# Router products made wide, gated sums turned, and the opening stage reordered in a two-layer transformer kernel

### What does this kernel compute?

```python
def _L1_ffn_ref(x, w1, w3, w2, wr):
    B, S, D = x.shape
    xr = x.reshape(-1, D)                                   # 2048 x 256
    route_probs = jax.nn.softmax(xr @ wr.T, axis=-1)        # 2048 x 8
    routes_k, indices_k = jax.lax.top_k(route_probs, 2)
    gates = routes_k / jnp.sum(routes_k, axis=-1, keepdims=True)
    h = jax.nn.silu(xr @ w1.T)
    h = jax.nn.silu(h @ w3.T)
    h = h @ w2.T
    out = jnp.zeros_like(xr)
    for k in range(2):
        out = out.at[indices_k[:, k]].add(gates[:, k:k + 1] * h)   # rows 0..7 only
    return out.reshape(B, S, D)
```

### What was edited?

Last stage: for each chunk of 512 tokens, the router product now has the router weights stationary (16 columns, high and low side by side, against the high part of the activations; 8 columns against the low part) and streams 512 tokens. ScalarE copies the 16 x 512 result to SBUF, and a small f32 product for each tile with a 16 x 8 matrix of two stacked identities turns it back and adds the two halves. The gated sums have the activations stationary (two blocks of 128 columns) and the 8 gate columns streamed, so that the sum comes out with features on partitions; the copy and two transposes behind it are gone. The order of work on TensorE, ScalarE and VectorE is new, and the early dummy Exp on ScalarE is gone. First stage: ScalarE takes the first root and two thirds of the weights' high parts before the lambda exponentials, VectorE copies the scale column earlier, TensorE's dummy products are spread otherwise (19, 5, 2 in place of 6, 16, 4), and the stores of chunks 2 and 3 carry two 128-row blocks each.

```diff
@@ first stage
-                    for j in range(NQ):
-                        sp.wait_ge(qk_lo_ok, NQ * c + j + 1)
-                        sp.wait_ge(qk_hi_ok, NQ * c + j + 1)
-                        for part, src in ((0, qk_hi), (1, qk_lo)):
-                            sp.dma_start(q_dram[part, b, P * j:P * (j + 1), t0:t0 + d.CH],
-                                         as_f32(src[:, c % 2, j, :])).then_inc(qk_out[c % 2], 16)
+                    wide = 1 if c < d.S // d.CH else 2
+                    for j in range(0, NQ, wide):
+                        for part, src, ok in ((0, qk_hi, qk_hi_ok), (1, qk_lo, qk_lo_ok)):
+                            sp.wait_ge(ok, NQ * c + j + wide)
+                            dst = q_dram[part, b, P * j:P * (j + wide), t0:t0 + d.CH]
+                            sp.dma_start(dst.rearrange("(j p) t -> p j t", p=P),
+                                         as_f32(src[:, c % 2, j:j + wide, :])).then_inc(qk_out[c % 2], 16)
+                            stored[c % 2] += 16
@@ VectorE
                 low(0)
+                dve.wait_ge(col_ok, 1)
+                nc.vector.tensor_copy(qs[:, 0:1], ps_v[:, 0, 0, 0:1]).then_inc(qs_ok, 1)
                 low_w(1)
                 var(1)
                 low_w(2)
-                dve.wait_ge(col_ok, 1)
-                nc.vector.tensor_copy(qs[:, 0:1], ps_v[:, 0, 0, 0:1]).then_inc(qs_ok, 1)
@@ ScalarE
+                norm_root(nc, act, w[0], 1)
+                act.wait_ge(w_in, 16)
+                high_w(0)
+                high_w(1)
                 act.wait_ge(dots, 1)
                 nc.scalar.activation(lam[0:1, 2:4], ps_v[0:1, 1, 1, 0:2], ACT.Exp).then_inc(exps, 1)
-                norm_root(nc, act, w[0], 1)
-                act.wait_ge(w_in, 16)
-                for part in range(3):
-                    high_w(part)
                 high(0)
+                high_w(2)
@@ TensorE
-                keep_busy(6)
+                keep_busy(19)
...
-                keep_busy(WARM)
+                keep_busy(5)
                 turn(0)
...
-                keep_busy(4)
+                keep_busy(2)
@@ last stage, VectorE
+                nc.vector.tensor_tensor(fold[:], ident[0:2 * NE, 0:NE], ident[0:2 * NE, NE:2 * NE], ALU.add)\
+                    .then_inc(fold_ok, 1)
+                low_h(0)
                 last_low()
-                dve.wait_ge(l_ps, d.NC)
+                low_h(1)
+                dve.wait_ge(l_ps, 1)
...
                 shares()
-                low_h(0)
                 places()
-                low_h(1)
+                low_h(2)
                 gates()
-                for c in range(2, d.NC):
-                    low_h(c)
+                low_h(3)
                 dve.wait_ge(a_ps, 1)
-                nc.vector.tensor_copy(acc[:], ps_a[0:NE, 0:d.E]).then_inc(acc_ok, 1)
+                nc.vector.tensor_copy(acc_t[:].rearrange("p k e -> p (k e)"), ps_a[:, 0:d.KT * NE]).then_inc(acc_ok, 1)
                 dve.wait_ge(a_ps, 2)
-                nc.vector.tensor_copy(acc_t[:].rearrange("p k e -> p (k e)"),
-                                      ps_l[:].rearrange("p t e -> p (t e)")[:, 0:d.KT * NE]).then_inc(acc_ok, 1)
@@ last stage, ScalarE
+                def routed(c):
+                    act.wait_ge(r_ps, c + 1)
+                    nc.scalar.activation(logits[:, c, :], route_bank(c), ACT.Copy).then_inc(r_ok, 1)
...
+                norm_root(nc, act, w, 1)
                 layer1(0)
-                for c in range(d.NC):
-                    if c + 1 < d.NC:
-                        layer1(c + 1)
-                    layer2(c)
+                for c in range(LAST):
+                    routed(c)
+                last_high()
+                layer1(1)
+                routed(LAST)
+                act.wait_ge(lmax_ok, 1)
+                nc.scalar.activation(ex[:], lg[:], ACT.Exp).then_inc(ex_ok, 1)
+                layer2(0)
+                layer1(2)
+                layer2(1)
+                layer1(3)
+                layer2(2)
+                layer2(3)
@@ last stage, TensorE
                 def route(c):
...
+                    x = [[turned_rows(d, keep, i, k, c * d.CH, d.CH) for k in range(d.KT)] for i in range(2)]
+                    both, high = route_bank(c), route_bank(c)[0:NE]
+                    nc.tensor.matmul(both, wr[:, 0].rearrange("p i e -> p (i e)"), x[0][0], start=True, stop=False)
+                    nc.tensor.matmul(high, wr[:, 0, 0, :], x[1][0], start=False, stop=False)
+                    nc.tensor.matmul(high, wr[:, 1, 0, :], x[1][1], start=False, stop=False)
+                    nc.tensor.matmul(both, wr[:, 1].rearrange("p i e -> p (i e)"), x[0][1], start=False, stop=True)\
+                        .then_inc(r_ps, 1)
+
+                def fold_rows(c):
+                    pe.wait_ge(r_ok, c + 1)
                     for j in range(TPC):
+                        ins = nc.tensor.matmul(ps_l[:, TPC * c + j, :], logits[:, c, j * P:(j + 1) * P], fold[:],
+                                               start=True, stop=True)
+                    return ins
...
                 def add_up(c):
                     pe.wait_ge(g_ok, 1)
                     pe.wait_ge(h2_ok, HALVES * (c + 1))
                     for j in range(TPC):
                         t = TPC * c + j
-                        ins = nc.tensor.matmul(ps_a[0:NE, 0:d.E], gate[:, t, :], h2[:, t, :], start=t == 0,
-                                               stop=t == d.NT - 1)
+                        for k in range(d.KT):
+                            ins = nc.tensor.matmul(ps_a[:, k * NE:(k + 1) * NE], h2[:, t, k * P:(k + 1) * P],
+                                                   gate[:, t, :], start=t == 0 and k == 0,
+                                                   stop=t == d.NT - 1 and k == d.KT - 1)
...
-                wide = itertools.chain(layer1_terms(0), layer1_terms(1))
+                layer1(0)
                 for c in range(LAST):
                     route(c)
                 turn_last()
+                layer1(1)
+                pe.wait_ge(fold_ok, 1)
+                for c in range(LAST):
+                    fold_rows(c)
                 route(LAST)
-                for c in range(d.NC):
-                    if 2 <= c + 1 < d.NC:
-                        layer1(c + 1)
-                    layer2(c)
-                    if c:
-                        add_up(c - 1)
-                add_up(d.NC - 1)
+                layer1(2)
+                fold_rows(LAST).then_inc(l_ps, 1)
+                layer2(0)
+                layer1(3)
+                layer2(1)
+                layer2(2)
+                for c in range(d.NC - 2):
+                    add_up(c)
+                layer2(3)
+                for c in (d.NC - 2, d.NC - 1):
+                    add_up(c)
```

More of the change, by code:

```diff
@@ L191, in stage_qkv @@
             st.sem(n) for n in ("dots", "exps", "row_1", "row_ok", "col_ok", "qs_ok"))
-        WARM = 16
         xn_ok, xt_ps, hi_ok, lo_ok = (st.sem(n) for n in ("xn_ok", "xt_ps", "hi_ok", "lo_ok"))
         qk_ps, qk_hi_ok, qk_lo_ok = (st.sem(n) for n in ("qk_ps", "qk_hi_ok", "qk_lo_ok"))
-        qk_out = scratch["qk_out"]
+        qk_out, stored = scratch["qk_out"], scratch["stored"]
         v_ps, v_ok, pad_ok = (st.sem(n) for n in ("v_ps", "v_ok", "pad_ok"))
@@ L581, in _ @@
                 for i in range(2):
-                    sp.wait_ge(scratch["qk_out"][i], 16 * (2 * d.E // P) * d.NC)
+                    sp.wait_ge(scratch["qk_out"][i], scratch["stored"][i])
                 for i, name in enumerate(("W_syn", "W_out")):
@@ L1891, in __init__ @@
         self.w2t = sb("w2t", [P, d.KT * d.E], F32)
-        self.wr_hi = sb("wr_hi", [P, d.KT * ne])
-        self.wr_lo = sb("wr_lo", [P, d.KT * ne])
+        self.wr = sb("wr", [P, d.KT, 2, ne])
         self.last_stats = sb("last_stats", [P, d.TPC, 6], F32)
@@ L2052, in weights_low @@
                         dve.wait_ge(rt_h, 3)
-                        nc.vector.tensor_tensor(rw.wr_lo[:], ps_f[:, 1, 0:d.KT * NE], as_f32(rw.wr_hi[:]),
-                                                ALU.subtract).then_inc(rt_l, 1)
+                        nc.vector.tensor_tensor(rw.wr[:, :, 1, :],
+                                                ps_f[:, 1, 0:d.KT * NE].rearrange("p (k e) -> p k e", e=NE),
+                                                as_f32(rw.wr[:, :, 0, :]), ALU.subtract).then_inc(rt_l, 1)
                 for n in range(NI):
@@ L2114, in _ @@
                         act.wait_ge(rt_ps, 4)
-                        nc.scalar.activation(rw.wr_hi[:], ps_f[:, 1, 0:d.KT * NE], ACT.Copy).then_inc(rt_h, 1)
+                        nc.scalar.activation(rw.wr[:, :, 0, :],
+                                             ps_f[:, 1, 0:d.KT * NE].rearrange("p (k e) -> p k e", e=NE),
+                                             ACT.Copy).then_inc(rt_h, 1)
                         nc.scalar.activation(rw.w2t[:], ps_f[:, 0, :], ACT.Copy).then_inc(rt_2, 1)
```

(66 more changed lines are left out.)

### What does the profiler show before the change?

How to read it: one execution, slowest core, us unless ns; L and a number is a source line. 1 busy time by engine, 2 the same in 40 slices (tenths; PEclk the granted TensorE clock), 3 DMA queues, 4 the chain that set the end, 5 groups by cost and what they waited for, 6 DMA issues and landing times. The chain is left out here.

```text
span 1211.0 us, 18514 instructions
## 1 busy us (share of the span) xinstructions
PE 1093.7 (90%) x7094; PEld 757.6 (63%) x7094; DVE 904.9 (75%) x1697; ACT 621.9 (51%) x1091; POOL 215.8 (18%) x176
## 2 busy tenths in 40 slices
PE   8889999999999988787767989999996999999978
PEld 7723333333333436676656768888885889898866
DVE  6688999999999634589888986555554878897832
ACT  3327788787887764776631233333334333433323
POOL 1306300000000002000034221000002644744300
PEclk9969999999999999888988999999998999999989
DMA  4863033033120000000000021011001000000010
GB/s 154 250 154 53 3 54 54 11 45 54 26 31 2 2 1 31 1 1 1 18 1 1 1 92 35 18 36 35 18 1 61 1 1 1 1 1 1 1 66 5
DMA packets 25418, 40.02 MB, mean 33 GB/s; under 512 B 3688, under 2 KB 12912, under 8 KB 25328
## 3 DMA queue, kind: packets, MB, share of 16 engines
q1 hardware_dynamic: 24752, 38.82, 13.3%
q10 hardware_dynamic: 576, 0.00, 0.0%
HBM read 28.06 MB, written 10.49 MB: 32 GB/s over the span
## 5 line engine op out<-in xcount | busy, mean ns | idle before, releaser
L769 DVE TENSOR_REDUCE att_mx<-att_ps_m 128x2 f32<-128x1024 f32 x256 | 310.9, 1225 | 24.6 <-PE att_ps_m L635 21.0
L746 ACT ACTIVATE att_prob<-att_ps_s 128x512 f32<-128x512 f32 x512 | 278.2, 596 | 89.6 <-PE att_ps_s L685 77.7
L701 PE MATMUL att_ps_o<-att_prob,v_rows 128*32 128x256 f32 (+1 forms) x1920 | 159.3, 405 | 0.0
L1979 POOL TENSOR_TENSOR qry_prod<-qry_qr,lin_ksum 128x512 f32<-128x512 f32 x64 | 92.9, 1452 | 303.0 <-ACT qry_qr L2100 288.9
L685 PE MATMUL att_ps_s<-qst,kst 50*128 50x512 f32 x512 | 128.0, 496 | 11.0 <-ACT att_prob L746 10.4
L685 PEld LDWEIGHTS att_ps_s<-qst,kst 50*128 50x128 f32 x512 | 48.1, 183 | 123.7 <-ACT att_prob L746 114.2
L635 PE MATMUL att_ps_m<-kst,qst 48*128 48x512 f32 x512 | 109.9, 424 | 10.0 <-DVE att_mx L769 7.2
L2100 ACT ACTIVATE qry_qr<-qry_ps_q 128x512 f32<-128x512 f32 x64 | 38.3, 598 | 132.9 <-PE qry_ps_q L153 124.0
L153 PE MATMUL qry_ps_o<-qry_m,qry_n_hi 128*128 128x256 f32 x512 | 99.2, 292 | 0.6 <-DVE qry_n_lo L2009 0.5
L701 PEld LDWEIGHTS att_ps_o<-att_prob,v_rows 128*32 128x32 f32 x1920 | 38.1, 108 | 84.6 <-ACT att_prob L746 71.1
L1690 DVE SCALAR_TENSOR_TENSOR key_k_lo<-kf_ps,key_k_hi 128x512 fp32r<-128x512 f32 x64 | 44.2, 691 | 61.6 <-ACT key_k_hi L1768 61.0
(11 more groups left out here) (427 smaller groups left out, 2330.7 us busy)
## 6 DMA issues: line engine op xcount, KB each, us to landing
qst<-qk_parts SPq DMA_DIRECT2D x48, 128.0 KB, 4.5
kst<-qk_parts SPq DMA_DIRECT2D x48, 128.0 KB, 6.4
qk_parts<-att_out SPq DMA_DIRECT2D x16, 256.0 KB, 4.8
qk_parts<-qk_lo SPq DMA_DIRECT2D x16, 256.0 KB, 5.0
residual<-L_attn_x SPq DMA_DIRECT2D x4, 512.0 KB, 7.5
lin_wq_raw<-L_attn_Wv SPq DMA_DIRECT2D x4, 512.0 KB, 3.7
lin_wq_raw<-L_attn_Wq SPq DMA_DIRECT2D x4, 512.0 KB, 5.8
lin_wq_raw<-L_attn_Wo SPq DMA_DIRECT2D x4, 512.0 KB, 3.8
```

The lines of the kernel that those rows point to most:

```text
L701: ins = nc.tensor.matmul(ps_o[32 * h:32 * h + 32, cols], vall[:, NS * b + s, h0 + h, :], prob[:, u % PR, h, cols], start=s == 0, stop=s == ...
L746: nc.scalar.activation(prob[:, u % PR, 2 * j + r, :], ps_s[:, (n + r) % BANKS, :], ACT.Exp).then_inc(exp_ok, 1)
L769: nc.vector.reduce_max(mx[:, v % 2, :, m], ps_m[:, n % 2], AX.X).then_inc(m_rd, 1)
L1979: nc.gpsimd.tensor_tensor(prod[:, u % 2, :], qr[:, u % 2, :], ksum[:, b, cols(n)], ALU.mult).then_inc(pr_ok, 1)
```

### How long did it take before?

| what | value |
|---|---|
| time, median of 3 runs | 1212.49 us (1210.98 to 1215.29) |
| profiled execution, its own time | 1212.83 us |
| its span | 1211.0 us |
| TensorE busy | 1093.7 us, 90% |
| VectorE busy | 904.9 us, 75% |
| ScalarE busy | 621.9 us, 51% |
| mean granted TensorE clock | 0.958 of full |
| first stage, until the attention's first product | 0 to 56.1 us |
| last stage | 1153.4 us to the end |

### Faster or slower?

Faster: a run takes 1.1% less time than it did.

The changed kernel takes 1199.08 us (median of 4 runs, 1198.40 to 1200.45) against 1212.82 us for the kernel before beside it: ratio 0.9887, 95% interval 0.9867 to 0.9907, so 13.7 us less. The profiled execution took 1199.47 us, its span is 1197.7 us, its mean granted clock 0.956 (0.958 before). The table compares two single executions; the new first stage's share in it varies from one execution to the next, as the first experiment shows.

What follows compares the result with a forecast made beforehand. The prediction took TensorE to set the end in the last stage, apart from about 2.5 us. It took 8 us off there and 4 us in front: 1212.5 - 8 - 4 = 1200 us, range 1194 to 1206.

Steps and rivals of the forecast that it cites:

- Idle time: Last stage: some 6 us of TensorE waiting should go, as first-layer chunks fill the waits and the second-layer product follows.
- The low clock: Last stage: 4.5 us (1.9 + 2.7) lost by router and second-layer products at low clock should go.
- The gated sums: Last stage: from 32 records, 7.1 us, to 64 at up to 185 ns, 11.8 us; 4.7 us more at most.
- Routing nearly even in work: Last stage: 96 narrow products, 9.0 us, become 16 wide ones, 3.7 us, plus folds, 5.4 us.
- The transposes at the end: Last stage: the turning behind the gated sums goes, saving 0.8 us.
- The first stage: Kernel's front: root first, normalized rows about 3 us earlier; attention starts 3 to 4 us earlier, counted as 4.
- The sum, 8 + 4: Whole kernel: about 8 us net less in the last stage plus 4 us in front, from 1212.5 to 1200 us.
- The strongest way to a slower kernel: 96 new f32 records at half clock, 0.37 us each, 18 us more; ends near 1218 us; slower given 2%.

Runs made afterwards that it cites:

- the first experiment: The new first stage alone put into the kernel before, last stage as before: 1210.11 us against 1213.70 us, ratio 0.9975.

### Why was the prediction right, and what it mis-sized?

The forecast was 1200 us, in a range of 1194 to 1206; 1199.08 us was measured. The main cause of the 13.7 us is the new order of work in the last stage. With router products and gated sums as before, and the narrow router products laid between wide ones as they were, the new order alone took the last stage, from its first first-layer product to the end of the residual add, from 55.4 to 45.5 us (the whole change: 45.0 us). The new order gives the second layer and the first layers of later chunks no softmax to wait for: before, TensorE stood still for 5.5 us behind the softmax and 1.6 us behind the last chunk's turned rows; afterwards 0.4 us, ahead of the turned rows. The wide router adds 2.4 us (45.5 to 43.1 with the old sums), and the turned sums take 1.9 us back (43.1 to 45.0). So the two new product forms together bring 0.5 us. Each of these stage lengths comes from one trace. The other 3 us or so come from the new first stage.

- Idle time: some 6 us of waiting should go. Right, a little low: 7.1 us of waiting went, and 0.4 us came. Of the 5.5 us behind the softmax, 1.28 us were ScalarE's table load between the Exp and the first layer's activation; in the new order the two table loads around the Exp fall where TensorE has other work.
- The low clock: 4.5 us of loss should go with the idle time. Wrong, and the chief error of mechanism. In the changed kernel equal work still shows 1.6 us (12 first-layer products, 4.34 us for 2.73), 1.5 us (24 second-layer products, 4.46 for 3.00), 0.6 us (32 records of sums, 4.09 for 3.47) and 0.9 us (the last product, 1.89 for 1.04) of loss, 4.5 us together. The clock falls there with no gap just ahead of it: the first time behind 24 fold records and four wide router products, the second time behind the turned sums. The step was not wrong for the order itself: with the old forms of both products, only 1.7 us of such loss were left (the second-layer products behind the last 24 narrow ones, 4.46 for 2.80). In both kernels with turned sums it fell, in one behind the first 32 sums, in the other (router as before) within the last 32, and the last product took 1.89 us; in the six kernels with the old sums, the one before among them, it took 1.04 us.
- The gated sums: up to 4.7 us more, from 185 ns for each of 64 f32 records. Mis-sized: they take 108 ns, 3.47 us for 32, which is even with the old form. The 185 ns were the mean of 22 weight loads of dummy products in the first stage, and that row mixes two speeds: six of these loads took 1.40 us from 11.81 us on (233 ns each), ten took 1.51 us from 13.30 us on (151 ns each), and eight of the same form, outside the row at 16.11 us, took 0.97 us (121 ns each). The slow ones go at the pace of 128-column f32 records at half clock elsewhere (eight in 1.83 us, 229 ns each), yet the granted clock of that stretch reads 1.00; why they were slow stays open. The number of streamed columns is not the reason, for both stream 128. The real cost of the form is the clock behind it.
- Routing nearly even in work: 9.0 us against 9.1. Mis-sized on both sides. The new form takes 7.5 us, wide products 3.7 us as said, and folds (the small products that turn the wide result back) 3.75 us (2.77 + 0.98) for 5.4. The old form costs more than 94 ns a product: the alternating part took 13.8 us, and its 24 first-layer products alone would take 5.5 us in a row (12 in 2.73), which leaves 8.3 us for 72 narrow ones, 115 ns each. The wide form alone, in the old order, gave 4.4 us: the alternating first part went from 13.8 to 8.6 us, and most of the folds fell into the wait behind the last chunk's turned rows, so that the stretch from there to the softmax grew by only 0.6 us (6.7 to 7.3).
- The transposes at the end, 0.8 us: the copy and the transposes went (0.42 + 0.30 us and the steps between), but the last product runs 0.85 us longer at half clock.
- The first stage, 4 us: the attention began 5.9 us earlier (3 to 4 were forecast), and with the new first stage alone the kernel was 0.9975 of before (0.9964 to 0.9986), 3.0 us, with 4 inside the interval of 1.7 to 4.4. Right, though part of what the opening gains is lost on the way. Traces of kernels that share this code spread by 3.4 us at the end of the attention, beside a half clock of different length at its opening; that this is the loss is argued, not shown.

The sum, 8 + 4, against 10.4 + 3.0. The 8 us are not the plain sum of the terms: these give 6.5 us with the sums charged at 4.7 us and 11.2 us with nothing charged for them, and 8 was a choice between the two. The stage came out 2.4 us better, since the sums cost nothing more in work, the folds and the old router were mis-sized and more waiting went, while the clock's loss did not go as forecast. These errors pull against each other, so the closeness of the total is partly luck.

The strongest way to a slower kernel, all new f32 records at half clock at 0.37 us each, did not come: the 96 records took 11.3 us (64 of the sums 7.56, 32 of the folds 3.75), and only a few of the sums' ran at the low clock.

### What carries over to other kernels?

When TensorE waits for a softmax or a normalization, look first for independent products that can stand in the gap: that was worth 9.9 us here, with the form of every product left as it was. Before turning a product to stream 8 columns in place of 256, look at what runs behind it: here equal busy time was not equal cost, for the following wide products took 4.46 us in place of 3.00. If many narrow products are needed, try them between wide ones rather than in a row: the same 72 narrow and 24 wide products took 13.8 us alternating and 17.7 us (2.98 + 10.99 + 3.69) with the narrow ones in one row. And before a row of a trace is used as a price, see whether it mixes two speeds: 22 loads with a mean of 185 ns held some of 233 ns, and loads of the same form took 121 ns shortly after.

### What did the runs show of the hardware?

I had tied the low clock to idle time. Here it fell with TensorE busy without a gap: in a row of 72 products of 8 columns the granted clock went from 1.00 through 0.86 to 0.50 of full (2.4 to 1.2 GHz), and behind 32 turned sums from 1.00 through 0.68 to 0.50. It is not strict: with the router as before, the 24 second-layer products behind the first 32 turned sums still took 2.93 us, and the fall came within the next 32. The same 72 narrow products, with two products of 512 columns ahead of each six, ran at full clock in three kernels, the one before among them. Half as many f32 sum records with 256 columns each, 16 in 3.55 us where 32 of 8 columns took 3.47, kept it too.

In a row and at full clock, records with 128 stationary columns that stream 8 to 128 columns followed each other at nearly the same pace: 107 ns for narrow router products, 108 ns for f32 sums that stream 8 columns, 115 ns for folds with 16 rows, 121 ns for f32 dummies that stream 128 columns. Eight fold records at half clock took 1.89 us, 236 ns each, twice their full-clock time.
